# A last stage reordered: expert numbers read earlier, the third bias on GpSimd, and two weight products in three f32r passes

## The chip, the cores and the metric

The kernel runs on one core of one Trainium2 chip. The metric is the device time of one execution in microseconds; lower is better. Three runs of the kernel before took 1568.11, 1569.66 and 1570.8 us; the median, 1569.66, is the time before.

## The reference

`x` holds 128 graphs of 64 nodes with 256 features, 8192 tokens in all, with a dense 64x64 adjacency for each graph. Four blocks follow each other, each as `x = x + block(layernorm(x))`: a graph attention, a feed-forward block with the two best of 8 experts for each token, a graph network of three layers, and a feed-forward block that picks one of 16 experts for each graph. The last two are the last stage of the kernel and all that the change touches but for one preparation:

```python
def _gcn_layer(x, adj, W, b):
    support = jnp.einsum('bnf,fh->bnh', x, W)
    return jnp.einsum('bnm,bmh->bnh', adj, support) + b
x = relu(_gcn_layer(n2, adj, W1, b1)); x = relu(_gcn_layer(x, adj, W2, b2)); out = _gcn_layer(x, adj, W3, b3)

scores = softmax(jnp.mean(n3, axis=1) @ Wg + bg)       # n3: the layernorm of the sum behind the graph network
idx = jnp.argmax(scores, axis=-1)                      # one expert for each graph
y = jnp.einsum('bsd,bdo->bso', n3, We[idx]) + be[idx][:, None, :]
out = take(scores, idx)[:, None, None] * y
```

All of it is float32.

## The kernel before

Each engine has its own program, written out by hand (`blk.sync`, `blk.gpsimd`, `blk.scalar`, `blk.tensor`, `blk.vector`), and semaphores tie them together. An engine works through its program in order, so what stands behind a wait in a program waits too. 8192 tokens are 64 tiles of 128 tokens (two graphs); 4 tiles make a group, so there are 16 groups.

Three stages follow each other. The attention runs over the 16 groups up to about 310 us of the trace. The routed experts run over up to 142 tiles of rows, to about 1027 us; their products are made in three f32r passes (L1192): each operand is split into a rounded part "hi" (a copy into an fp32r tile) and a rest "lo", and hi x hi, hi x lo and lo x hi are added. The last stage (`stage_c` in each engine's program) takes a pipeline over the groups: in step n PE makes the graph network of group `g` = n, the transposes and the gate of `gp` = n - 1, and the expert product of `gl` = n - 2.

In the order of PE (`stage_c`, L1363): `aggregate1` (adjacency times the normed rows, L1258), the first half of `graph_expert` of `gl`, `layer1` (three f32r passes, L1269 to L1274), the second half of `graph_expert`, `n3_transposes` of `gp`, `support2` (rows times W2, f32, L1283), `graph_logits` of `gp`, `aggregate2`, `support3` (rows times W3, f32, L1313), `spread_gate` of `gp` (a product that brings gate and expert number to all partitions, L1347), `aggregate3`.

The expert's weights are not in SBUF: for each group 8 matrices of 256 KB are fetched. `take_gate` on DVE writes the expert numbers into `expert` (L1807), SP waits for that in `load_wsel` (L536), reads the 8 numbers one by one (L542) and issues a DMA for each (L544) into `wsel`, which has one buffer. `graph_expert` (L1359) waits for four of them in each half. POOL (GpSimd) waits for `expert` too, and gathers the experts' bias rows (`gather_be`, L745); it also gathers the routed experts' results of the group two steps ahead (`gather_y`, 8 indirect DMAs, L736) and does the small rsqrt steps of both norms. DVE does `add_b3` (third bias, L1751) and `add_x3` (L1759) at the end of a step, `finish` (output of `gl`, L1814 and L1820), `add_x2` (L1677), statistics, `graph_sum` (L1772) and the small operations of `graph_gate` (L1786 to L1798). ACT moves PSUM to SBUF and applies relu and norm. In SP's step stand, in this order: `load_adj_c`, `store_out`, `load_wsel`, `load_c`.

Of the kernel before, what the change touches and what calls it, by code (L numbers as in the profile page):

```python
# [98 lines left out]
def program(nc, x, adjT, maskT, wqkT, wv, wg0, bg0, w1, w3, w2, gw, gbT, gb3, wg1, bg1, we, be, const, out):  # L99
    ctx = ExitStack()  # L100
    with ctx:  # L101
# [30 lines left out]
        gw1_hi = sb("gw1_hi", [P, KD, D], F32R)  # L132
        gw1_lo = sb("gw1_lo", [P, KD, D], F32R)
# [45 lines left out]
        hsum = c(GT * D, "p (j n) -> p j n", j=GT)  # L179
        x3 = c(2 * GT * D, "p (s j n) -> p s j n", s=2, j=GT)  # L180
        n3T = c(GT * KD * P, "p (j k n) -> p j k n", j=GT, k=KD)
# [4 lines left out]
        agg_lo = w_lo[:, 0:KD * GT * P].rearrange("p (k n) -> p k n", k=KD)  # L186
        assert c.at <= 21504
# [56 lines left out]
        n3 = xg[:, 1]  # L244
# [9 lines left out]
        expert = sb("expert", [P, 2, GT], I32)  # L254

# [83 lines left out]
        gw1_hi_ready = sem("gw1_hi_ready")  # L339
        gw1_ready = sem("gw1_ready")  # L340
        wsel_in = [sem(f"wsel_in{pair}") for pair in range(2)]
        x2_in = [sem(f"x2_in{s}") for s in range(2)]
# [24 lines left out]
        x3_done = sem("x3_done")  # L367
# [10 lines left out]
        lg_exp = sem("lg_exp")  # L378
        spread_done = sem("spread_done")
# [29 lines left out]
        def _(sp):  # L409
# [97 lines left out]
            def load_c(g):  # L507
                wait(sp, x3_done, g.n - 1)
                sp.dma_start(x2[:, g.slot], tokens4(x1_dram, g.n)).then_inc(x2_in[g.slot], 16)
# [11 lines left out]
            straight(FI + 4, FI + 5, stage_f(1, 1))  # L521
            for par in range(2):
                load_c(At(0, par))
                load_adj_c(At(0, par))

            looped(sp, FI + 5, ITEMS, stage_f(1, 1))
# [7 lines left out]
            def load_wsel(g):  # L534
# [4 lines left out]
                sp.sem_inc(sp_held, 1)  # L539
                for j in range(GT):  # L540
                    for b in range(2):
                        e = sp.value_load(expert[b * NODES:b * NODES + 1, g.slot, j:j + 1],  # L542
                                          min_val=0, max_val=E1 - 1)
                        sp.dma_start(wsel[:, j, b], we[ds(e, 1), :, :].rearrange("e (k p) n -> p (e k) n", p=P)  # L544
                                     ).then_inc(wsel_in[j // 2], 16)
# [27 lines left out]
        def _(pool):  # L573
# [151 lines left out]
            def gather_y(g, part):  # L725

                wait(pool, x2_done, g.n - 1)
                pool.wait_ge(slots_copied, GROUPS + g.n)
                pool.sem_inc(pool_held, 1)
                copy_slots(g)  # L730
                pool.wait_ge(slots_copied, GROUPS + g.n + 1)
                pool.sem_inc(pool_held, 1)
                for j in range(GT):
# [14 lines left out]

            def norm2(g):
                rsqrt(g, mv1, mv3_done, ve1, ve3_done, rstd1, pow3_done, shift1, rstd3_done)  # L750

            def stage_c(nxt2, nxt, prev, part=0):
                def body(h, par):
                    if prev:
                        rsqrt(At(h, par, -1), mv2, mv4_done, ve2, ve4_done, rstd2, pow4_done, shift2, rstd4_done)
                    if nxt2:
                        gather_y(At(h, par, 2), part)
                    if nxt:
                        norm2(At(h, par, 1))
                    if prev:  # L760
# [7 lines left out]
            for par in range(2):  # L768
                gather_y(At(0, par), 0)
# [7 lines left out]
            norm2(At(0, 0))  # L777
            straight(0, 1, stage_c(True, True, False))
# [9 lines left out]
        def _(act):  # L788
# [132 lines left out]
            for s in range(2):  # L921
# [5 lines left out]
            act.activation(gw1_hi.rearrange("p k n -> p (k n)"), gw_sb[:, 0].rearrange("p k n -> p (k n)"),  # L927
                           ACT.Copy).then_inc(gw1_hi_ready, 1)
# [51 lines left out]
            def relu1(g, o):  # L980
                act.wait_ge(y1_mm, 2 * g.n + o + 1)
                act.activation(hT[:, o], bank[2 + o][:, :], ACT.Relu, bias=gbT_sb[:, 0, o:o + 1]
# [953 lines left out]
```

## Time and profile before

| what | before |
|---|---|
| median of three runs | 1569.66 us |
| the profiled execution, its own time | 1570.75 us |
| its span, first to last instruction | 1569.0 us |
| mean granted TensorE clock, share of full | 0.918 |
| busy share of the span: PE, PE weight loads, DVE, ACT, POOL | 84%, 71%, 48%, 37%, 41% |
| the last stage | about 1027 to 1569 us |

The profile is one execution. Busy shares are means over three stages with different limits; only rows of the last stage tell what an edit there is worth. In a timeline row the first number is the start in us from the start of the span, the second the length of the row, then engine, line, operation, tiles, sizes and how many instructions were merged; in brackets stands the idle time of the engine ahead of it and what ended it. A matmul of f32 operands stands as two instructions, so "x16" there are 8 matmuls.

### The profile page before, as it was taken

The page shows a single profiled execution, that of the slowest core. Times are in us where ns is not written, and L with a number is a line of the kernel's source. Part 1 is how long each engine was busy: PE and PEld are TensorE (multiplying, and loading weights), DVE is VectorE, ACT ScalarE, POOL GpSimd, SP SyncE. Part 2 cuts the span into 40 slices and gives each one's busy share as a digit, 9 for nine tenths or more (in the row PEclk, how much of TensorE's full clock was granted, in tenths as well). Part 3 has the DMA queues.
Part 4 walks back from the last instruction along what each step waited for, and adds up shares of the span by engine and source line. Part 5 has one row for each costly group of instructions (what it writes and reads, how often), then busy time and mean ns, then how long its engine had stood idle before and what let it go on. Part 6 is the DMA issues. An engine that isn't in the chain of part 4 may idle for free. (4 is left out here: it accounts for less than half of the span.)

```text
span 1569.0 us, 29251 instructions
## 1 busy us (share of the span) xinstructions
PE 1325.6 (84%) x7700; PEld 1120.1 (71%) x7701; DVE 754.3 (48%) x2063; ACT 575.5 (37%) x1193; POOL 642.1 (41%) x791
## 2 busy tenths in 40 slices
PE   6999787399998999999999999977767777667773
PEld 5888676288887888888888888865555555555651
DVE  2657744644343444444454444445454554545642
ACT  4877555133232333333323333343432333323330
POOL 2542266647777734412221240014444544545221
PEclk9999888599999999999999999998988889888996
DMA  8465254346667556424433441115455544555335
GB/s 251 136 186 166 88 176 157 127 135 214 203 211 214 189 173 180 134 94 134 136 90 97 130 120 53 47 36 143 125 149 162 169 140 124 154 166 161 110 97 144
DMA packets 182621, 224.46 MB, mean 143 GB/s; under 512 B 33584, under 2 KB 155312, under 8 KB 182576
## 3 DMA queue, kind: packets, MB, share of 16 engines
q1 hardware_dynamic: 140080, 121.16, 25.0%
q0 software_dynamic: 42496, 102.79, 22.5%
q8 instruction: 17, 0.28, 0.1%
q14 instruction: 28, 0.23, 0.1%
HBM read 159.40 MB, written 64.49 MB: 143 GB/s over the span
## 5 line engine op out<-in xcount | busy, mean ns | idle before, releaser
L938 ACT ACTIVATE hsT_hi<-bank 128x512 fp32r<-128x512 f32 x142 | 85.0, 598 | 398.7 <-PE bank L1216 398.7
L1359 PE MATMUL bank<-work 128*64 128x256 f32 x512 | 90.5, 516 | 123.8 <-DMA work<-in_we 123.8
L1702 DVE TENSOR_TENSOR work<-bank,work 128x512 f32<-128x512 f32 x142 | 98.3, 692 | 198.7 <-ACT work L933 99.7
L1192 PE MATMUL bank<-w_hi,xsT_hi 128*128 x568 | 191.7, 419 | 0.0
L1192 PE MATMUL bank<-w_lo,xsT_hi 128*128 x568 | 179.6, 398 | 0.0
L1192 PE MATMUL bank<-w_hi,xsT_lo 128*128 x568 | 176.7, 392 | 0.0
L1359 PEld LDWEIGHTS bank<-work 128*64 128x64 f32 x512 | 45.3, 182 | 158.7 <-issue 114.1
L581 POOL TENSOR_TENSOR ve<-mv,cst 128x4 f32<-128x4 f32 x64 | 13.1, 205 | 349.3 <-DVE mv L1413 348.7
L611 POOL DMA_INDIRECT xs_dram<-xg,slot_now x128 | 126.5, 988 | 51.7 <-issue 33.0
L1695 DVE TENSOR_TENSOR hsT_lo<-bank,hsT_hi 128x512 fp32r<-128x512 f32 x142 | 98.3, 692 | 102.0 <-ACT hsT_hi L938 102.0
L736 POOL DMA_INDIRECT work<-ys_dram,slot_now x128 | 125.5, 980 | 47.4 <-issue 34.1
L640 POOL TENSOR_TENSOR w_lo<-work,w_hi 128x1024 fp32r<-128x1024 f32 x48 | 113.6, 2384 | 42.7 <-issue 24.0
L633 POOL DMA_DIRECT2D w_hi<-in_w x48 | 35.8, 764 | 227.0 <-PE bank L1192 227.0
L1192 PEld LDWEIGHTS bank<-w_hi,xsT_lo 128*128 128x128 f32 x568 | 107.8, 190 | 25.6
L1192 PEld LDWEIGHTS bank<-w_lo,xsT_hi 128*128 128x128 f32 x568 | 108.1, 190 | 25.1
L933 ACT ACTIVATE work<-bank 128x512 f32<-128x512 f32 x142 | 85.0, 599 | 102.3 <-PE bank L1192 102.3
L745 POOL DMA_INDIRECT work<-in_be,expert x64 | 62.9, 982 | 123.1 <-DVE expert L1807 106.9
L826 ACT ACTIVATE work<-work,shift,rstd 128x256 f32<-128x256 f32 x192 | 99.3, 588 | 29.5 <-POOL shift L587 29.1
L1708 DVE COPY work<-bank 128x256 f32<-128x256 f32 x142 | 60.3, 425 | 99.1 <-PE bank L1192 99.1
L1192 PEld LDWEIGHTS bank<-w_hi,xsT_hi 128*128 128x128 f32 x568 | 97.8, 192 | 11.9
L1216 PE MATMUL bank<-cst,work 128*128 128x128 f32 x568 | 86.6, 276 | 12.9 <-POOLq L644 10.4
L1192 PEld LDWEIGHTS bank<-w_hi,hsT_hi 128*128 128x128 f32 x568 | 86.7, 189 | 15.0 <-issue 4.0
(174 smaller groups left out, 2712.0 us busy)
## 6 DMA issues: line engine op xcount, KB each, us to landing
work<-in_we SPq DMA_DIRECT2D x128, 256.0 KB, 4.4
work<-in_w POOLq DMA_DIRECT2D x48, 512.0 KB, 5.6
w_hi<-in_w POOLq DMA_DIRECT2D x48, 512.0 KB, 6.1
work<-xs_dram SPq DMA_DIRECT2D x142, 128.0 KB, 2.1
ys_dram<-work SPq DMA_DIRECT2D x142, 128.0 KB
work<-in_x SPq DMA_DIRECT2D x16, 512.0 KB, 3.8
x_dram<-work SPq DMA_DIRECT2D x16, 512.0 KB, 3.1
n_dram<-work SPq DMA_DIRECT2D x16, 512.0 KB, 3.3
```

The lines of the kernel that those rows point to most:

```text
L611: pool.indirect_dma_start(xs_dram[part], IndirectOffsetOnAxis(ap=at, axis=0), xg[:, q.slot, j], None).then_inc(scattered[q.slot], 16)
L640: pool.tensor_tensor(in_ring(w_lo, w, slot), w_raw[w], in_ring(w_hi, w, slot).bitcast(F32), ALU.subtract).then_inc(lo_done, 1)
L736: pool.indirect_dma_start(yg[:, g.slot, j, c], None, ys_dram[part], IndirectOffsetOnAxis(ap=at, axis=0)).then_inc(yg_in[g.slot], 16)
L745: pool.indirect_dma_start(beg[:, j], None, be, IndirectOffsetOnAxis(ap=expert[:, g.slot, j:j + 1].bitcast(U32), axis=0)).then_inc(beg_in[g ...
L826: return [act.activation(dst[:, j], src[:, j], ACT.Identity, scale=rstd[:, j:j + 1], bias=shift[:, j:j + 1]) for j in range(GT)]
L933: act.activation(g_sb[:, i.slot], bank[2 + i.slot][:, :], ACT.Gelu).then_inc(gelu_done, 1)
L938: act.activation(hsT_hi[:, i.slot], bank[0][:, :], ACT.Copy).then_inc(hsT_hi_ready, 1)
L1192: mm = pe.matmul(to, a[:, k * P:(k + 1) * P], w[:, ds(w_columns + k * n, n)], start=(a is hi and w is w_hi and k == 0), stop=(a is lo and ...
L1216: mm = pe.transpose(bank[0][:, k * P:(k + 1) * P], h_sb[:, i.slot, k * P:(k + 1) * P], ident)
L1359: mm = pe.matmul(bank[6 + pair][half, j * D:(j + 1) * D], n3T[:, 2 * pair + j, k, half], wsel[:, 2 * pair + j, b, k], start=(k == 0), stop ...
L1695: dve.tensor_tensor(hsT_lo[:, i.slot], bank[0][:, :], hsT_hi[:, i.slot].bitcast(F32), ALU.subtract).then_inc(hsT_ready, 1)
L1702: dve.tensor_tensor(h_sb[:, i.slot], bank[4 + i.slot][:, :], g_sb[:, i.slot], ALU.mult).then_inc(h_done, 1)
```

## The change

- `support2` and `support3` are made in three f32r passes. ACT copies each half of the relu's output into `hT_hi` (`hi_h`), DVE makes the rest `hT_lo` (`lo_hT`), and all three weight matrices are split instead of the first alone. `support3` comes in two calls, and into banks 2 and 3.
- The step is reordered: PE begins with `layer1`; `aggregate1` of the next group stands behind `support3`; the halves of `graph_expert` stand behind `layer1` and behind `aggregate2`; `graph_logits` stands between the halves of `support3`.
- DVE writes the expert numbers into `picked` as soon as the argmax is known; SP reads them there and no longer from `expert`, and loads the two halves in two calls, each when the half of `wsel` is free. On SP `load_c` moves ahead of `store_out` and `load_wsel`.
- The third bias is added to `x2` by GpSimd (`add_b3`, one pass over the group); DVE adds the last layer's result from PSUM to that in two halves. `gather_y` is halved around `norm2`.
- The rows of `x1` go to a buffer of their own (`x1c`, one), `n3T` has two slots, `hsum` is gone.

The core of the diff:

```diff
-                sp.wait_ge(expert_ready, g.n + 1)
-                wait(sp, out_mm, 2 * g.n)
-                for j in range(GT):
+                if pair == 0:
+                    sp.wait_ge(picked_ready, g.n + 1)
+                wait(sp, out_mm, 2 * g.n - 1 + pair)
+                for j in (2 * pair, 2 * pair + 1):
                     for b in range(2):
-                        e = sp.value_load(expert[b * NODES:b * NODES + 1, g.slot, j:j + 1],
+                        e = sp.value_load(picked[row:row + 1, g.slot, 0:1], min_val=0, max_val=E1 - 1)
...
             def stage_c(nxt2, nxt, prev, last):          # SP
                     if nxt:
                         load_adj_c(At(h, par, 1))
+                    if nxt2:
+                        load_c(At(h, par, 2))
                     if last:
                         store_out(At(h, par, -2))
                     if prev:
-                        load_wsel(At(h, par, -1))
-                    if nxt2:
-                        load_c(At(h, par, 2))
+                        load_wsel(At(h, par, -1), 0)
+                        load_wsel(At(h, par, -1), 1)
...
+            def add_b3(g):                                # POOL
+                pool.wait_ge(n2_done, g.n + 1)
+                pool.tensor_tensor(x2[:, g.slot], x2[:, g.slot],
+                                   gb3_sb[:, :].unsqueeze(1).to_broadcast([P, GT, D]), ALU.add
+                                   ).then_inc(b3_added, 1)
...
                     if nxt2:                              # POOL, stage_c
-                        gather_y(At(h, par, 2), part)
+                        gather_y(At(h, par, 2), range(0, 2), part)
                     if nxt:
                         norm2(At(h, par, 1))
+                    if nxt2:
+                        gather_y(At(h, par, 2), range(2, GT), part)
+                    if nxt:
+                        add_b3(At(h, par, 1))
                     if prev:
                         gather_be(At(h, par, -1))
...
-            act.activation(gw1_hi.rearrange("p k n -> p (k n)"), gw_sb[:, 0].rearrange("p k n -> p (k n)"),
+            act.activation(gw_hi.rearrange("p l k n -> p (l k n)"), gw_sb.rearrange("p l k n -> p (l k n)"),
...
+            def hi_h(g, layer, k):                        # ACT
+                act.wait_ge((h1_ready, h2_ready)[layer], 2 * g.n + k + 1)
+                act.activation(hT_hi[:, k], hT[:, k], ACT.Copy).then_inc(hT_hi_ready, 1)
...
+            def support(to, layer, g, j):                 # PE
+                for n, (a, w) in enumerate(((hT_hi, gw_hi), (hT_hi, gw_lo), (hT_lo, gw_hi))):
+                    if n == 2 and j == 0:
+                        pe.wait_ge(hT_ready, 4 * g.n + 2 * layer)
+                    for k in range(KD):
+                        mm = pe.matmul(to[:, j % 2 * D:(j % 2 + 1) * D], a[:, k, j * P:(j + 1) * P], w[:, layer, k],
+                                       start=(n == 0 and k == 0), stop=(n == 2 and k == KD - 1))
+                return mm
...
+            def lo_hT(g, layer, k):                       # DVE
+                dve.wait_ge(hT_hi_ready, 4 * g.n + 2 * layer + k + 1)
+                dve.tensor_tensor(hT_lo[:, k], hT[:, k], hT_hi[:, k].bitcast(F32), ALU.subtract
+                                  ).then_inc(hT_ready, 1)
...
                 link(dve.tensor_scalar(lg_s[:, 1:2], lg_s[:, 1:2], -1.0, float(E1), ALU.mult, ALU.add))
+                dve.tensor_copy(picked[:, g.slot], lg_s[:, 1:2]).then_inc(picked_ready, 1)
```

The order of a step afterwards: PE `layer1(g)`, `graph_expert(gl, 0)`, `support2(g)`, `n3_transposes(gp)`, `aggregate2(g)`, `graph_expert(gl, 1)`, `support3(g, 0)`, `graph_logits(gp)`, `support3(g, 1)`, `aggregate1(g1)`, `spread_gate(gp)`, `aggregate3(g)`. DVE `stats_x3(gp)`, `lo_hT(g, 0)` twice, `finish(gl, 0)`, `add_x2(g1)` twice, `stats_x2(g1)`, `lo_hT(g, 1)` twice, `graph_sum(gp)`, `finish(gl, 1)`, `graph_gate(gp)`, `lo_agg1(g1, 0)`, `take_gate(gp)`, `add_x3(g, 0)`, `lo_agg1(g1, 1)`, `add_x3(g, 1)`. ACT relu and copy of both halves, `norm_x3(gp)`, `copy_s2` twice, `copy_n3T` twice, relu and copy of both halves, `norm_x2(g1)`, `exp_lg(gp)`, `copy_s3` twice, `hi_agg1(g1)` twice.

## Rows read from the trace of the kernel before

**Rows 1.** Groups by line, 1071 to 1500 us: busy, mean ns, idle before, releaser.
```profile
L1359 PE MATMUL bank<-work 128*64 128x256 f32 x416 | 73.2, 513 | 96.8 <-DMA work<-in_we 96.8
```
**Rows 2.** Stretches: length, busy PE, PEld, DVE, ACT, POOL, clock, DMA share, GB/s.
```profile
1270.00:1277.50 7.50, 0.00 (x1) 0.00 (x1) 3.09 (x11) 0.60 (x1) 4.85 (x8) 0.69 0.85 218
1277.50:1283.00 5.50, 5.50 (x21) 3.28 (x22) 1.56 (x3) 0.00 (x0) 4.03 (x5) 0.50 0.96 304
...
1082.88:1535.09 452.21, 329.26 (x1805) 249.04 (x1805) 229.68 (x668) 157.30 (x306) 193.14 (x269) 0.87 0.50 143
```
**Rows 3.** Timeline of PE in one step of the last stage.
```profile
1277.50 3.68 PE L1359 MATMUL bank<-work 128*64 128x256 f32 x16 [7.50 <-DMA work<-in_we]
...
1284.97 1.95 PE L1359 MATMUL bank<-work 128*64 128x256 f32 x16
1286.85 1.10 PE L1333 MATMUL bank<-cst,xg 128*128 128x128 f32 x8
1287.78 3.62 PE L1283 MATMUL bank<-gw_sb,work 128*128 128x256 f32 x16
...
1291.52 0.71 PE L1292 MATMUL bank<-work 128*128 128x128 f32 x4
...
1292.63 1.06 PE L1300 MATMUL bank<-work 128*128 128x128 f32 x8
```
**Rows 4.** Timeline of DVE in the same step.
```profile
1286.96 0.69 DVE L1814 TENSOR_TENSOR work<-bank,work 128x512 f32<-128x512 f32 x1 [1.17 <-PE bank L1359]
1287.69 0.88 DVE L1820 SCALAR_TENSOR_TENSOR work<-work,gate 128x256 f32<-128x256 f32 x2
1288.66 1.28 DVE L1772 TENSOR_REDUCE m_T<-work 128x8 f32<-128x512 f32 x2
...
1293.44 0.13 DVE L1786 SCALAR_TENSOR_TENSOR lg<-bank,bg_sb 8x16 f32<-8x16 f32 x1
...
1294.70 0.14 DVE L1794 TENSOR_SCALAR lg_s<-lg_s 8x1 f32<-8x1 f32 x1
...
1299.23 0.15 DVE L1807 CAST expert<-bank 128x4 int32<-128x4 f32 x1
```
**Rows 5.** Timeline of PE: the first, the eighth and the fifteenth first-half expert product.
```profile
1082.88 0.69 PE L1359 MATMUL bank<-work 128*64 128x256 f32 x2 [9.47 <-DMA work<-in_we]
...
1309.95 0.69 PE L1359 MATMUL bank<-work 128*64 128x256 f32 x2 [7.22 <-DMA work<-in_we]
...
1535.09 5.17 PE L1359 MATMUL bank<-work 128*64 128x256 f32 x28 [8.73 <-DMA work<-in_we]
```
**Rows 6.** Timeline of PE in the routed experts' stage: f32r matmuls, 256 columns.
```profile
906.02 0.64 PE L1192 MATMUL bank<-w_hi,hsT_hi 128*128 x4
906.50 0.64 PE L1192 MATMUL bank<-w_lo,hsT_hi 128*128 x4
```
**Rows 7.** Groups by line, 1071 to 1500 us, as in the first group.
```profile
L1759 DVE TENSOR_TENSOR work<-work 128x1024 f32<-128x1024 f32 x14 | 17.2, 1225 | 0.5
...
L992 ACT ACTIVATE work<-bank,gbT_sb 128x512 f32<-128x512 f32 x26 | 16.0, 663 | 0.0
```
**Rows 8.** Single lines, whole span: count, ns min/median/max, first and last start, form.
```profile
L927 ACT ACTIVATE gw_hi<-gw_sb x1: 629/629/629, 304.2 to 304.2; 128x512 fp32r<-128x512 f32 x1
...
L1730 DVE TENSOR_TENSOR gw_lo<-gw_sb,gw_hi x1: 681/681/681, 792.6 to 792.6; 128x512 fp32r<-128x512 f32 x1
...
L640 POOL TENSOR_TENSOR w_lo<-work,w_hi x48: 2330/2392/2410, 44.5 to 918.8; 128x1024 fp32r<-128x1024 f32 x48
```
**Rows 9.** SP's queue: one load of 8 matrices, and the landing times of L544.
```profile
1300.67 9.71 SPq L544 DMA_DIRECT2D work<-in_we  x8
...
DMA to landing us min/median/max: 2.6/4.4/7.6
```
**Rows 10.** Timeline of POOL: one gather of bias rows.
```profile
1301.69 0.95 POOL L745 DMA_INDIRECT work<-in_be,expert  x1 [0.30 <-issue]
```
**Rows 11.** Timeline of ACT behind its weight split at 304 us.
```profile
312.00 0.38 ACT L943 ACTIVATE xsT_hi<-bank 128x256 fp32r<-128x256 f32 x1 [7.13 <-PE bank L1184]
```

More of the change, by code:

```diff
@@ L722, in _, with gather_y @@
                 prepare(q, q - E0, q % 2)
[L725 to L733, printed above, removed]
+            def gather_y(g, tiles, part):
+                if tiles[0] == 0:
+                    wait(pool, x2_done, g.n - 1)
+                    pool.wait_ge(slots_copied, GROUPS + g.n)
+                    pool.sem_inc(pool_held, 1)
+                    copy_slots(g)
+                    pool.wait_ge(slots_copied, GROUPS + g.n + 1)
+                    pool.sem_inc(pool_held, 1)
+                for j in tiles:
                     for c in range(2):
@@ L777, in _ @@
             norm2(At(0, 0))
+            add_b3(At(0, 0))
             straight(0, 1, stage_c(True, True, False))
@@ L1025, in body @@
                     if cur:
-                        copy_s2(g, 0)
-                        copy_s2(g, 1)
+                        relu2(g, 0)
+                        hi_h(g, 1, 0)
+                        relu2(g, 1)
+                        hi_h(g, 1, 1)
+                    if nxt:
+                        norm_x2(g1)
                     if prev:
@@ L1358, in graph_expert, with stage_c @@
                             half = slice(b * NODES, (b + 1) * NODES)
-                            mm = pe.matmul(bank[6 + pair][half, j * D:(j + 1) * D], n3T[:, 2 * pair + j, k, half],
+                            mm = pe.matmul(bank[6 + pair][half, j * D:(j + 1) * D], n3T[:, g.slot, 2 * pair + j, k, half],
                                            wsel[:, 2 * pair + j, b, k], start=(k == 0), stop=(k == KD - 1))
                 mm.then_inc(out_mm, 1)
-            def stage_c(cur, prev, last):
+            def stage_c(nxt, cur, prev, last):
                 def body(h, par):
-                    g, gp, gl = (At(h, par, d) for d in (0, -1, -2))
+                    g1, g, gp, gl = (At(h, par, d) for d in (1, 0, -1, -2))
                     if cur:
-                        aggregate1(g)
+                        layer1(g)
                     if last:
@@ L1370, in body @@
                     if cur:
-                        layer1(g)
-                    if last:
-                        graph_expert(gl, 1)
+                        support2(g)
                     if prev:
@@ L1376, in body @@
                     if cur:
-                        support2(g)
+                        aggregate2(g)
+                    if last:
+                        graph_expert(gl, 1)
+                    if cur:
+                        support3(g, 0)
                     if prev:
@@ L1380, in body @@
                     if cur:
-                        aggregate2(g)
-                        support3(g)
+                        support3(g, 1)
+                    if nxt:
+                        aggregate1(g1)
                     if prev:
@@ L1837, in body @@
                         add_x2(g1, 0)
+                        add_x2(g1, 1)
+                        stats_x2(g1)
+                    if cur:
+                        lo_hT(g, 1, 0)
+                        lo_hT(g, 1, 1)
+                    if prev:
+                        graph_sum(gp)
                     if last:
@@ L1840, in body @@
                     if prev:
-                        graph_sum(gp)
+                        graph_gate(gp)
                     if nxt:
-                        add_x2(g1, 1)
-                        stats_x2(g1)
+                        lo_agg1(g1, 0)
                     if prev:
-                        graph_gate(gp)
                         take_gate(gp)
                     if cur:
-                        add_b3(g)
-                        add_x3(g)
+                        add_x3(g, 0)
+                    if nxt:
+                        lo_agg1(g1, 1)
+                    if cur:
+                        add_x3(g, 1)
                 return body
```

173 lines of the change are left out of this document (88 added, 85 removed).

## The prediction

> **What bounds the kernel now.** I read the view of instructions by line first, limited to the last stage, because every edit but one small one lies there. PE's only large wait in it is at the expert matmul L1359: 96.8 us of idle time over 13 steps, ended by the load of the expert weights [rows 1]. The stretches say what that wait does besides. In 1270.00 to 1277.50 PE is idle while the DMA engines are 0.85 busy; in the 5.50 us behind it PE works at a granted clock of 0.50, that is at 1.2 of its two levels 1.2 and 2.4 GHz [rows 2].
>
> The timelines of one step give the loop. From the first expert matmul (1277.50) PE goes on with the rest of its step until DVE writes `expert` (1299.38) [rows 3, 4], which is 21.9 us. From `expert` to the next expert matmul (1309.95) pass 10.6 us of loading, and PE has run out of work 7.22 us before it ends [rows 4, 5]. Together 32.45 us. The whole stage agrees: from the first to the fifteenth first-half expert matmul, 1082.88 to 1535.09, there are 14 steps of 32.3 us [rows 5]. So a step costs what lies on PE and DVE between "weights here" and "expert number known", plus a load. Work that is moved out of this loop into the load's time is free until PE no longer waits.
>
> **The change part by part.** I walk the new step with time 0 at the first expert matmul.
>
> Expert half 0, at the low clock as now: 3.7 [rows 3]. Then `support2`, now 24 f32r matmuls instead of 8 f32 ones. The same shape (128x128 weights, 256 columns, three passes) stands in the stage before: four matmuls start every 0.48 us, 0.12 each [rows 6], so 24 x 0.12 = 2.9. The f32 form took 3.6 (1287.78) [rows 3]. With 0.3 for the tail of the low clock it ends at 6.9. `n3_transposes` 0.93 (1286.85 to 1287.78), `aggregate2` 2.17 (1291.52 to 1292.63, and 1.06), which ends at 10.0; expert half 1 at the full clock 1.95, to 11.9 [rows 3].
>
> Beside half 1 ACT and DVE make the split of layer 2's output: two `relu2` of 0.66, and behind each a copy `hi_h`, which is the form of L927, 0.63 [rows 7, 8]. The first relu starts behind the first half of `aggregate2`, at 9.15; the four in a row end at 11.75. Then `lo_hT`, the form of L1730, 0.68 [rows 8], to 12.45. `graph_sum` follows on DVE, 1.28, to 13.75; `finish(gl, 1)`, 0.69 and 0.88, to 15.35 [rows 4]. The first half of `support3` (12 x 0.12 = 1.4) and the logits of PE lie beside this. The gate up to the expert number takes 1293.44 to 1294.84, 1.4 [rows 4], and the new copy `picked` 0.15 as the cast L1807 does [rows 4]. The number is known at 17.0, where before it took 21.9. What left the loop: `layer1`, the second half of `support3`, `spread_gate`, the rest of the gate and `take_gate`. What came in: two ACT copies, `lo_hT`, the copy `picked`, and `finish(gl, 1)`, which now stands ahead of the gate on DVE.
>
> The load itself is the same 8 DMAs. SP issues one each 1.33 us (8 in 9.71) [rows 9], and half 0 needs four. SP's queue is reordered: `load_c` now stands ahead of `store_out` and the load, and waits for `add_x2` (about 7.3 in the new step), `store_out` for `finish(gl, 1)` (15.35); both are issued before 17.0. So I keep 10.6 for the load, as in this step. Its bounds: four issues (5.4) plus the shortest landing, 2.6, or the longest, 7.6 [rows 9], that is 8.0 to 13.0.
>
> The new period is 17.0 + 10.6 = 27.6, against 32.3: 4.7 less. In the load's time PE does what was taken out. PE is now busy 329.26 / 14 = 23.5 in a step [rows 2], less twice 3.6 - 2.9 is 22.1; of 27.6 that leaves 5.5 idle, nearly 5 of it in front of half 0, against 7.2 to 7.5. I keep the low clock on half 0 therefore; a shorter idle with the full clock would take 3.7 - 1.95 = 1.7 and the 0.3 off the loop, too, 2.0.
>
> GpSimd: `add_b3` comes to it, one pass over 128x1024; its subtraction of that size, L640, took 2.39 [rows 8]. Its step is busy 193.14 / 14 = 13.8 [rows 2], with gaps of 0.30 around each of 12 gathers [rows 10] 3.6, some 1.5 of other gaps: 18.9, with `add_b3` 21.3. That is under 27.6, so it costs nothing. Queued behind it is `gather_be`, then the rsqrt and half of `gather_y` of the next step. If the period fell to about 23, this queue would be the next to be late. Halving `gather_y` around `norm2` lets `norm2` run four gathers, 5.0, earlier: behind `add_x2` and the statistics of DVE, at about 11 to 13 in the new step. The other four gathers then run to 18.0 and `add_b3` to 20.4.
>
> DVE: off two `add_b3` of 0.69 (the form of L1814) and one `add_x3` of 1.23; on two `add_x3` of 0.69, four `lo_hT` of 0.68 and `picked`: +1.6 on 229.68 / 14 = 16.4 [rows 2, 4, 7, 8]. ACT: +4 x 0.63 = 2.5 on 157.30 / 14 = 11.2 [rows 2, 8]. Both stay under the period; what of them lies in the loop is counted above.
>
> Outside the steady steps: the weight split is over three matrices. On ACT it is 1.1 to 1.3 longer, in front of a wait of 7.13 for PE [rows 11], which hides it. On DVE it stands in the middle of the expert stage ahead of work that PE needs: two more times 0.55 (L1759's 1024 columns are 0.55 longer than L1730's 512) [rows 7, 8], +1.1. The step that leads to the first load gains what a later one gains, 4.7. At the end, with no next group, the order is that of before; I count nothing.
>
> Sum: 15 x 4.7 = 70.5, less 1.1, is 69.4 saved. The profiled execution took 1570.75, so 1501.3; it stands 1.1 above the median, 1569.66, so 1500.
>
> A rule against this change: all 48 runs of L640 lie within the row's 2.33 to 2.41 us [rows 8], but no DVE instruction with two SBUF inputs ran beside one of them, so the row can't show a port in dispute. The Trainium skill, "SBUF — State Buffer", section "Who interferes with whom", states that a VectorE instruction with two SBUF inputs and a GpSimd instruction that reads SBUF block each other for the whole instruction, whichever issues second. By the row `add_b3` is free; by that rule it may hold up `lo_hT`, `finish` or `add_x2` (case B below).
>
> **The rivals.**
> A. The load hides nearly whole. `gather_be` now starts after `add_b3`, at 20.4 and so 3.4 behind `picked`, instead of straight behind `expert`, so the first weights may land alone. With 8.0 for the load the period is 25.0; if PE then keeps its clock, 23.0, where GpSimd's 21.3 and PE's 22.1, less the 2.0 of the low clock, come near. Time: 1500 - 15 x 2.6 = 1461 at 25.0, and 1431 at 23.0. Against it: landings of 4.4 in the median [rows 9].
> B. `add_b3` (2.39) and a DVE instruction in the loop get in each other's way in each step: period 30.0, time 1500 + 15 x 2.4 = 1536. Against it: in the walk `add_b3` runs at 18.0 to 20.4, when DVE is at PSUM-fed work (`take_gate`, `lo_agg1`, `add_x3`).
> C. Slower than before: transfers bunch. In the load the DMA engines are already 0.85 to 0.96 busy at 218 to 304 GB/s [rows 2]. Now `store_out` (0.5 MB) is issued 1.6 ahead of the load, and the second half of `gather_y` (0.5 MB) just before it. If both go ahead of the weights at 218 GB/s the load is 4.8 longer: 15.4, period 32.4, no gain. From there each further 0.5 MB ahead of them (the next `gather_be` or x1 rows) is 2.4 x 15 = 36: with one, 1574 + 36 = 1610. It decides from a load of 15.3. For it: the busy share. Against it: before, `gather_be` was issued in the same 10.6.
> D. The change doesn't do what it says: three passes are not cheaper because each needs its own weights, and a weight load lasts 0.19. At 0.19 a matmul one and a half supports in the loop cost 36 x 0.07 = 2.5 more: period 30.1, 1538. Against it: the spacing of 0.12 of just this shape [rows 6].
>
> **How the numbers follow.** Forecast, period 26 to 30, 0.70; A (23 to 26) 0.14; B 0.05; C 0.09, of which 0.02 within the bound and 0.07 above; D 0.02. Predicted: 1500. The load's bounds alone give 1461 to 1536. Taking a part of A in on the low side, 1455 to 1535 leaves about 0.07 below and 0.13 above. Faster by over 0.2% (about what a measurement of this kernel can tell from no change): 0.70 + 0.14 + 0.05 + 0.02 = 0.91. Within: 0.02. Slower: 0.07.
>
> **What would show it.** Right: first-half expert matmuls 27 to 28 us apart, each still ended by the weights' DMA, with 4 to 5 us of idle PE before it; `support2` matmuls 0.12 apart; `picked` about 17 behind the expert matmul and the weights 10 to 11 behind `picked`. Wrong: PE's largest wait in the stage at another line (then A, and the engine named there sets the step); an `add_b3` or `lo_hT` that lasts much longer than 2.4 or 0.68 (B); weights 13 or more behind `picked` (C); matmuls of the supports 0.19 apart (D). What would break the sum itself is a gate that comes later than 17: everything DVE does between the expert matmul and the gate enters the period one to one.

## The result, and the profile after

| what | before | after |
|---|---|---|
| median of four runs | 1569.14 us | 1492.63 us (1487.67 to 1496.28) |
| ratio, 95% interval | | 0.9509 [0.9478, 0.9541] |
| profiled execution, its span | 1570.75, 1569.0 us | 1487.67, 1485.7 us |
| mean granted TensorE clock | 0.918 | 0.938 |
| first, fifteenth first-half expert matmul | 1082.88, 1535.09 | 1077.71, 1454.12 |
| mean of the 14 steps between them | 32.30 us | 26.89 us |
| expert matmul to number known, mean | 21.8 us | 19.0 us |
| number known to next expert matmul, mean | 10.7 us | 8.2 us |

Forecast were 1500 and a step of 27.6; both came close. The inside of the step did not: the number was to be known after 17.0 and the load to take 10.6. The number is `expert` in before and `picked` in after, and the last two rows are means of the first 13 of the 14 steps.

Instructions by line, 1071 to 1420 us of after, with columns as in [rows 1]: PE's wait for weights is down from 96.8 to 8.4 us in 13 steps, and an expert matmul instruction lasts 385 ns in the mean instead of 513.

```profile
L1395 PE MATMUL bank<-work 128*64 128x256 f32 x416 | 50.6, 385 | 8.5 <-DMA work<-in_we 8.4
```

The largest waits of the same stretch (engine and line, what it waited for: us in all, times, longest):

```profile
ACT work L848 <- POOL shift L596: 76.0, 13, 7.1
DVE work L1858 <- DMA work<-in_be,expert: 65.6, 13, 6.4
POOL ve L590 <- DVE mv L1455: 60.8, 13, 9.4
PEld bank L1319 <- DVE w_lo L1793: 49.6, 13, 5.0
PE bank L1319 <- DVE w_lo L1793: 47.0, 13, 4.8
```

The second is the one to notice. L1858 is `finish(gl, 0)`: it adds the bias rows that `gather_be` brings, and DVE stands 5.0 us a step until they land. In one step, the timeline of PE (start, length, line, [idle before it and what ended that]):

```profile
1263.89 1.95 PE L1395 MATMUL bank<-work 128*64 128x256 f32 x16 [0.80 <-DMA work<-in_we]
1265.77 0.51 PE L1319 MATMUL bank<-gw_hi,w_hi 128*128 128x256 f32 x2
1266.12 0.40 PE L1319 MATMUL bank<-gw_lo,w_hi 128*128 128x256 f32 x2
1266.35 0.40 PE L1319 MATMUL bank<-gw_hi,w_lo 128*128 128x256 f32 x2
...
1278.25 0.51 PE L1319 MATMUL bank<-gw_hi,w_lo 128*128 128x256 f32 x2 [3.27 <-DVE w_lo L1793]
...
1290.41 1.95 PE L1395 MATMUL bank<-work 128*64 128x256 f32 x16 [0.51 <-DMA work<-in_we]
```

DVE in the same step:

```profile
1269.99 0.69 DVE L1858 TENSOR_TENSOR work<-bank,work 128x512 f32<-128x512 f32 x1 [4.79 <-DMA work<-in_be,expert]
...
1276.93 1.26 DVE L1793 TENSOR_TENSOR w_lo<-work,w_hi 128x512 fp32r<-128x512 f32 x2
1278.11 1.27 DVE L1815 TENSOR_REDUCE m_T<-work 128x8 f32<-128x512 f32 x2
...
1280.84 0.15 DVE L1829 SCALAR_TENSOR_TENSOR lg<-bank,bg_sb 8x16 f32<-8x16 f32 x1
...
1282.30 0.14 DVE L1838 CAST picked<-lg_s 8x1 int32<-8x1 f32 x1
...
1285.06 0.15 DVE L1851 CAST expert<-bank 128x4 int32<-128x4 f32 x1
```

GpSimd in the same step, then SP's load:

```profile
1277.10 0.55 POOL L590 TENSOR_TENSOR ve<-mv,cst 128x4 f32<-128x4 f32 x1 [3.81 <-DVE mv L1455]
1277.73 1.36 POOL L592 TENSOR_TENSOR rstd<-ve,cst 128x4 f32<-128x4 f32 x1
...
1284.88 2.36 POOL L762 TENSOR_TENSOR work<-work,gb_sb 128x1024 f32<-128x1024 f32 x1
1287.41 0.96 POOL L755 DMA_INDIRECT work<-in_be,expert  x1 [0.17 <-issue]
...
1291.84 0.99 POOL L755 DMA_INDIRECT work<-in_be,expert  x1 [0.30 <-issue]
```

```profile
1283.87 8.52 SPq L552 DMA_DIRECT2D work<-in_we  x8
...
DMA to landing us min/median/max: 2.7/3.3/4.6
```

So there are two loops now, and they meet. The weights loop is the predicted one: expert matmul, gate, load. The other runs through GpSimd: the bias gather lets `finish(gl, 0)` go, behind which DVE has `add_x2` and the statistics; these let `norm2` go, behind which GpSimd has half of `gather_y`, `add_b3` and the next bias gather. The late DVE also makes PE wait in the middle of the step: that wait at L1319, 47.0 us in all, is now PE's largest in the stage. 1.37 us after it the clock falls. Stretches of after (columns as in [rows 2]): expert half 0, the wait for `lo_hT`, the rest of the first half of `support3`, and its second half, at 1.2 GHz.

```profile
1263.89:1265.77 1.88, 1.88 (x16) 1.09 (x16) 0.73 (x2) 0.59 (x1) 1.50 (x4) 1.00 0.94 307
1274.98:1278.25 3.27, 0.00 (x1) 0.01 (x1) 3.05 (x12) 0.00 (x0) 1.07 (x2) 1.00 0.40 132
1278.25:1279.62 1.37, 1.37 (x12) 1.15 (x12) 1.37 (x3) 0.00 (x0) 1.21 (x3) 0.98 0.00 0
1279.62:1282.35 2.73, 2.73 (x15) 2.73 (x13) 2.45 (x11) 2.67 (x7) 2.01 (x3) 0.50 0.19 45
```

### The profile page after: what moved, and what is told of

It is laid out like the page before. It is cut to its first block, busy times and chain, and to the rows that moved or that the text cites. A ratio compares the mean times of both kernels' runs of the same rounds, so it can differ in the third digit from the quotient of the medians.

```text
span 1485.7 us, 30002 instructions
## 1 busy us (share of the span) xinstructions
PE 1298.6 (87%) x7956; PEld 1120.1 (75%) x7957; DVE 779.0 (52%) x2127; ACT 614.4 (41%) x1257; POOL 690.6 (46%) x807
## 4 chain that ended last, share of the span: by engine, by line
PE 38%; POOL 13%; issue 9%; DVE 3%; DMA 3%; SPq 1%; ACT 0%; POOLq 0%; DVEq 0%
PE bank L1227 31%; POOL work L746 6%; PE bank L1251 3%; POOL work L755 2%; POOL rstd L592 2%; PE bank L1219 2%; DMA work<-in_be,expert 1%; DMA work<-in_we 1%; DVE work L1720 1%; PE bank L1319 1%; POOL ve L590 1%; POOL work L762 1%; SPq L551 1%; SPq L552 1%; DMA w_hi<-in_w 0%
## 5 line engine op out<-in xcount | busy, mean ns | idle before, releaser
L590 POOL TENSOR_TENSOR ve<-mv,cst 128x4 f32<-128x4 f32 x64 | 19.8, 309 | 189.4 <-DVE mv L1455 188.6
L1319 PE MATMUL bank<-gw_hi,w_lo 128*128 128x256 f32 x256 | 61.4, 327 | 47.0 <-DVE w_lo L1793 47.0
L1449 DVE BATCH_NORM_STATS2 st<-work 128x6 f32<-128x256 f32 x256 | 89.6, 411 | 10.9 <-DMA wv_sb<-in_wv 9.3
L1227 PE MATMUL bank<-w_hi,hsT_hi 128*128 x568 | 90.9, 283 | 4.4 <-DVE hsT_lo L1738 4.4
```

The source lines that it names most:

```text
L1227: mm = pe.matmul(to, a[:, k * P:(k + 1) * P], w[:, ds(w_columns + k * n, n)], start=(a is hi and w is w_hi and k == 0), stop=(a is lo and ...
L1319: mm = pe.matmul(to[:, j % 2 * D:(j % 2 + 1) * D], a[:, k, j * P:(j + 1) * P], w[:, layer, k], start=(n == 0 and k == 0), stop=(n == 2 and ...
L1449: ins = dve.bn_stats(st[:, j], src[:, j])
```

## The experiments

In the expectations, theory 1 says that the GpSimd loop, through the wait of `finish(gl, 0)`, holds the step of after; theory 2 that the weights loop does; theory 3 that `add_b3` on GpSimd blocks DVE. All of them in one table. The step is the start of the fifteenth first-half expert matmul less that of the first, by 14; "number" and "load" are the two parts of it as above; the last column counts how many of 14 first halves of the expert product took over 2.4 us, where the full clock gives 1.95 and the low one 3.68, so that some part of them ran at the low clock.

| kernel | ratio to before, 95% | step | number | load | halves over 2.4 us |
|---|---|---|---|---|---|
| before | 1 | 32.30 | 21.8 | 10.7 | 14 |
| after | 0.9509 [0.9478, 0.9541] | 26.89 | 19.0 | 8.2 | 0 |
| order_only | 0.9465 [0.944, 0.9489] | 27.04 | 18.4 | 8.8 | 2 |
| passes_only | 1.0462 [1.0436, 1.0489] | 36.93 | 26.4 | 10.8 | 14 |
| passes_only_2 | 1.0615 [1.0576, 1.0653] | 38.46 | 28.1 | 10.7 | 14 |
| half_load | 0.9371 [0.9341, 0.9402] | 25.72 | 18.8 | 7.3 | 0 |
| finish_late | 0.9472 [0.9436, 0.9507] | 26.48 | 17.4 | 9.2 | 9 |
| b3_on_dve | 0.9491 [0.9457, 0.9525] | 26.85 | 17.7 | 9.4 | 5 |
| finish_late_b3_on_dve | 0.9355 [0.931, 0.94] | 25.14 | 15.7 | 9.4 | 10 |
| gate_first | 0.9327 [0.9292, 0.9361] | 24.51 | 16.5 | 8.0 | 0 |
| late_number | 0.9694 [0.9642, 0.9747] | 29.28 | 19.0 | 10.3 | 14 |
| before_no_bias | 0.991 [0.9873, 0.9947] | 30.90 | 22.9 | 8.2 | 14 |
| after_no_bias | 0.9081 [0.9041, 0.9122] | 22.49 | 14.5 | 8.0 | 0 |
| gate_first_f32 | 0.9348 [0.9304, 0.9392] | 24.89 | 16.9 | 8.0 | 0 |

### Which half of the change does it

order_only is after with the layers' products in f32 as before:

```diff
-                for n, (a, w) in enumerate(((hT_hi, gw_hi), (hT_hi, gw_lo), (hT_lo, gw_hi))):
...
+                    mm = pe.matmul(to[:, j % 2 * D:(j % 2 + 1) * D], hT[:, k, j * P:(j + 1) * P],
+                                   gw_sb[:, layer, k], start=(k == 0), stop=(k == KD - 1))
...
-                        hi_h(g, 0, 0)
-                        hi_h(g, 0, 1)
...
-                        lo_hT(g, 0, 0)
-                        lo_hT(g, 0, 1)
```

> The changed kernel with support2 and support3 in f32 as before; hi_h and lo_hT are left out, so only the reordering, the early expert numbers and the bias on GpSimd are left of the change. By the prediction's walk the three passes take 0.7 and 0.35 off the loop and put 0.63 and 0.68 onto it, so the order alone should give the whole gain: 1480 to 1505. Theory 1 says the same, and a little less time is possible, because norm2 on GpSimd no longer runs beside lo_hT (its first two operations took 1.9 beside lo_hT, 1.25 elsewhere): period 26 to 27.5. If the passes were half of the gain: 1530.

Measured 1481.84 us, 0.9465: the whole gain of after is there without the passes.

passes_only is before with `hi_h` (there `split_h`), `lo_hT` and the three passes; `norm_x3` moves behind the second `relu1`, and `support3` waits for both copies, where in before it starts behind the first relu:

```diff
+                        split_h(g, 0, 0)
+                        relu1(g, 1)
+                        split_h(g, 0, 1)
...
-                                            gw_sb[:, 2, k], start=(k == 0), stop=(k == KD - 1))
+                    mm = support(bank[j // 2], 2, g, j)
```

> The kernel before with the three f32r passes in support2 and support3 (hi_h on ACT behind each relu, lo_hT on DVE), and nothing else of the change. Its loop of 32.3 us holds both supports whole: 2 x 0.7 less. The split for layer 2 hides beside the experts and the transposes; the one for layer 3 puts 0.63 + 0.63 + 0.68 in front of support3's last pass, of which the first pass hides 1 or so: about +0.8. Period 31.5 to 32.3, time 1557 to 1570. If the passes carry a good part of the gain: below 1540.

Measured 1637.78 us, 1.0462. That is 68 above the expected range. PE in one step of it:

```profile
1281.41 1.06 PE L1349 MATMUL bank<-cst,xg 128*128 128x128 f32 x8 [1.72 <-ACT xg L830]
...
1291.42 0.51 PE L1298 MATMUL bank<-gw_hi,w_hi 128*128 128x256 f32 x2 [3.81 <-ACT w_hi L993]
...
1293.47 0.63 PE L1298 MATMUL bank<-gw_hi,w_hi 128*128 128x256 f32 x2
1293.89 0.63 PE L1298 MATMUL bank<-gw_lo,w_hi 128*128 128x256 f32 x2
```

and ACT, whose queue holds the second relus and copies behind the exponential of the gate:

```profile
1288.59 0.21 ACT L1020 ACTIVATE lg_e<-lg_k 8x16 f32<-8x16 f32 x1 [2.64 <-DVE lg_k L1811]
```

The transposes wait 1.72 where they didn't [rows 3]. `support3` waits 3.81 for the second copy, 2.5 more than the 1.29 for the relu in the step of [rows 3], and then needs 4.74 (to 1296.16) where the f32 form took 3.65, because the clock has fallen: 0.43 for two matmuls instead of 0.24. Less the 0.7 that `support2` gains, 1.7 + 2.5 + 1.1 - 0.7 is 4.6, and the step is 4.6 longer. I had put the first wait down to my move of `norm_x3`, so passes_only_2 keeps it between the relus:

```diff
-                        relu1(g, 1)
-                        split_h(g, 0, 1)
                         norm_x3(gp)
+                        relu1(g, 1)
+                        split_h(g, 0, 1)
```

> The run passes_only had, beside the three passes, the norm of the third sum moved behind the second relu on ACT; here it keeps its place between the two relus. In passes_only the transposes waited 1.7 us for that norm and support3 3.8 us for the split, after which PE ran support3 at the low clock. If the move of the norm was the cause of the loss: period 32.3 or less, time 1555 to 1570. If the split in the old order is: period 34 to 36, time 1590 to 1625.

Measured 1663.27 us, 1.0615: worse again, and above the expected range, so it wasn't the move. In one of its steps the transposes wait 0.40 instead of 1.72, but `graph_logits` waits 1.66 for `graph_sum` and `support3` 4.64 for the copy. In both arrangements tried in the old order the split's copies lie on the way to the number, and cost more than TensorE saves.

### What holds the step of after

half_load fetches one of the two matrices of each tile and multiplies both graphs by it; half of the weights is left out:

```diff
-                    for b in range(2):
+                    for b in range(1):
...
-                pe.wait_ge(wsel_in[pair], 4 * 16 * (g.n + 1))
+                pe.wait_ge(wsel_in[pair], 2 * 16 * (g.n + 1))
```

> The changed kernel, but each pair of graphs of a tile takes the weights of the first graph's expert: four expert matrices are fetched for a group instead of eight (this leaves out half of the weight fetches and so gives other numbers in the output). Two issues of 1.3 us and 0.5 MB go from each half. Theory 1 (loop through the bias gather and GpSimd): nothing waits for these weights for long (8.4 us of PE's idle time in 13 steps), period 26.3 to 26.9, time 1483 to 1495. Theory 2 (loop through the weights): the load falls from 8.2 by two issues, 2.6, the period to about 24.3, time 1450 to 1460.

Measured 1466.57 us, between the two theories. PE no longer waits for weights, and the step is only 1.2 shorter: the weights loop isn't the only one.

finish_late moves `finish(gl, 0)` on DVE behind the statistics:

```diff
                     if last:
-                        finish(gl, 0)
                         add_x2(g1, 0)
...
                         stats_x2(g1)
+                    if last:
+                        finish(gl, 0)
```

> The changed kernel with one move on DVE: finish(gl, 0), which waits for the gathered bias rows, stands behind add_x2 and stats_x2 instead of ahead of them. Theory 1 (the changed kernel's step of 26.9 us is set by a loop through GpSimd: bias gather lands, finish, add_x2, stats_x2, norm2, second half of gather_y, add_b3, next bias gather): the wait of DVE for the gather, 5.0 us a step, leaves the loop, and the step falls until the next loop holds it: GpSimd's own queue (about 21 to 22.5) or the weights (E0 to picked some 14 to 15, load 8.2, so 22 to 23.5). Period 22 to 24.5, time 1492.6 - 15 x 2.4 to 4.9 = 1420 to 1457. Theory 2 (the step is still set by the loop through the expert weights, as in the prediction): the gate is no earlier by more than a few tenths, period 26.5 to 27, time 1486 to 1497.

Measured 1485.09 us: theory 1 fell in this form. The wait is gone, since only 3.9 us in two times are left of the 65.6, but the step is only 0.4 shorter:

```profile
DVE work L1858 <- DMA work<-in_be,expert: 3.9, 2, 2.3
```

DVE and GpSimd in two of its steps show one reason:

```profile
1226.55 2.94 DVE L1832 TENSOR_SCALAR lg_k<-lg,lg_s 8x16 f32<-8x16 f32 x1
...
1253.11 3.73 DVE L1864 SCALAR_TENSOR_TENSOR work<-work,gate 128x256 f32<-128x256 f32 x2
```

```profile
1227.08 2.38 POOL L762 TENSOR_TENSOR work<-work,gb_sb 128x1024 f32<-128x1024 f32 x1
...
1253.78 2.37 POOL L762 TENSOR_TENSOR work<-work,gb_sb 128x1024 f32<-128x1024 f32 x1
```

An instruction of 0.22 us takes 2.94 and ends with `add_b3` (1229.49 and 1229.46). From 1118 to 1411 us this is so in 11 steps, each time with one operation of the gate or of `finish`, in 9 of them ahead of `picked`. In after it is so once: there `add_b3` starts behind the gate (1284.88, where `picked` is written at 1282.44). The wait that was taken away had kept the two apart. By the Trainium skill, "SBUF — State Buffer", section "Who interferes with whom", VectorE instructions with two SBUF inputs and VectorE's two-port modes, which tensor_scalar can enter, take an exclusive port pair that they share with GpSimd, and the one that comes second blocks for the other's whole instruction. The trace agrees: the held ones are TENSOR_SCALAR, TENSOR_TENSOR and SCALAR_TENSOR_TENSOR with SBUF inputs, for 2.2 to 3.3 us. Which of the two came second the recorded starts don't tell, since the held one starts first.

Two more things take from the gain. The first is the clock, as in this first half:

```profile
1239.53 2.89 PE L1395 MATMUL bank<-work 128*64 128x256 f32 x16 [2.98 <-DMA work<-in_we]
```

9 of the 14 first halves take over 2.4 us, and the mean is 2.64 instead of 1.95. The second is the load, 9.2 instead of 8.2; the first bias gather is issued 3.1 us behind the number in the mean, where in after it is 4.6.

b3_on_dve puts the third bias on DVE, ahead of `lo_agg1`:

```diff
-                pool.wait_ge(n2_done, g.n + 1)
-                pool.tensor_tensor(x2[:, g.slot], x2[:, g.slot],
+                dve.wait_ge(n2_done, g.n + 1)
+                dve.tensor_tensor(x2[:, g.slot], x2[:, g.slot],
...
                     if nxt:
+                        add_b3(g1)
                         lo_agg1(g1, 0)
```

> The changed kernel with one part undone: the third bias is added on DVE (one pass over 128x1024 ahead of lo_agg1, 1.23 us, in a place where DVE waited 1.4 us for ACT) and no longer on GpSimd. Theory 1 (the step of 26.9 us runs round the loop bias gather, finish, add_x2, stats_x2, norm2, half of gather_y, add_b3, bias gather): 2.4 us leave the loop, until the loop through the weights holds at about 25.5 to 26: period 24.5 to 26, time 1455 to 1480. Theory 2 (only the loop through the weights): nothing or 1 us worse, period 26.9 to 28, time 1492 to 1510.

Measured 1485.31 us, missed: the number comes 1.3 earlier and the load takes 1.2 longer. The bias gather has come nearer to it (3.8 us behind the number instead of 4.6), which fits, but no run isolates this. finish_late_b3_on_dve joins the two edits:

```diff
                         stats_x2(g1)
+                    if last:
+                        finish(gl, 0)
...
+                        add_b3(g1)
                         lo_agg1(g1, 0)
```

> finish(gl, 0) behind stats_x2 as in the run finish_late, and the third bias on DVE. In finish_late a DVE operation of the gate or of finish lasted 2.2 to 3.3 us in 11 of 13 steps, each time beside the add_b3 of GpSimd. Theory 3 (the two engines held each other up there, and that took back most of what the move had gained): without add_b3 on GpSimd these operations last 0.16 to 0.5 again, E0 to picked falls from 17.6 to about 14.8, the period from 26.5 to 23.5 to 24.5, time 1435 to 1455. Theory 4 (they were late for another reason, such as the clock or the DMAs): they stay long and the time stays at 1480 to 1490, or gets worse by DVE's extra 1.2 a step.

Measured 1466.6 us: the number is known after 15.7 (17.4 in finish_late) and no operation of the gate lasts over 0.4 us, which bears theory 3 out in kind. The gain is less than expected: the load stays at 9.4, and 10 of the 14 first halves run at 1.2 GHz in part or whole (2.90 us in the mean). gate_first adds two moves to that: the gate ahead of `finish(gl, 1)`, and `store_out` between the halves of the load.

```diff
+                        load_wsel(At(h, par, -1), 0)
                         store_out(At(h, par, -2))
-                        load_wsel(At(h, par, -1), 0)
                         load_wsel(At(h, par, -1), 1)
...
+                        graph_gate(gp)
                         finish(gl, 1)
-                        graph_gate(gp)
```

> As finish_late_b3_on_dve, and the gate stands ahead of finish(gl, 1) on DVE; on SP the output's store stands between the two halves of the weight load, so that SP doesn't wait for finish ahead of the load. The expert number is known 1.6 us earlier, and the store's 0.5 MB no longer lie ahead of the weights. If the loop through the weights holds the step (theory 3), another 1.6 to 2 us a step go: period 21.5 to 23, time 1410 to 1435. If another loop holds by then (GpSimd's queue of some 21, or PE's 20 to 21 with the norm of the graph network's output), less: down to nothing, 1440 to 1450.

Measured 1461.97 us, 0.9327 of before, and so ahead of both kernels; less than I expected. Its waits, 1071 to 1420 us:

```profile
POOL work L756 <- DVE expert L1848: 77.4, 15, 15.1
...
DVE work L1855 <- DMA work<-in_be,expert: 31.0, 12, 7.6
...
PE bank L1360 <- ACT xg L839: 19.6, 14, 3.2
```

The bias gather now waits for `expert`, and DVE again for the bias rows. gate_first_f32 takes the three passes out of it, by the edit of order_only:

```diff
-                        lo_hT(g, 0, 0)
-                        lo_hT(g, 0, 1)
...
-                        lo_hT(g, 1, 0)
-                        lo_hT(g, 1, 1)
```

> The kernel gate_first with the layers' products in f32 again: no splits on ScalarE and DVE, 16 matmuls a layer of f32 instead of 24 of f32r; nothing is left out. In the kernel after the passes gave nothing (order_only 0.9465 against 0.9509). If the reason is that the split's operations on the busy engines cost what TensorE saves, the same holds here: within 8 us of gate_first's 1462. If TensorE's time counts now that the other loops are shorter, it is slower than gate_first by 1 to 2 us a step: 1478 to 1495.

Measured 1463.86 us, within 2 us of gate_first: here too the passes are worth nothing that can be seen.

### The two causes alone

late_number is after with the load issued on `expert`:

```diff
-                    sp.wait_ge(picked_ready, g.n + 1)
+                    sp.wait_ge(expert_ready, g.n + 1)
```

> The kernel after, but the queue that issues the weight loads waits for the broadcast tile `expert` instead of `picked` and reads the numbers there; nothing is left out. In the kernel after `expert` was written 2.8 us behind `picked` (282.30+0.14 against 1285.06+0.15 in the step at 1263.89). If the early number is worth its lead, the load starts 2.8 later and the step goes from 26.9 to 28.5 to 29.7, the time to 1517 to 1535. If the GpSimd loop alone holds the step and the weights loop has slack, the step stays at 26.9 to 27.5, under 1500.

Measured 1522.82 us, step 29.28, as expected, though its inside is not a load that simply starts 2.8 later. The number (now `expert`) is known after 19.0, as in after, since DVE's wait for the bias rows has gone; what grew is the load, 10.3, and the clock of the half behind it fell. SP and PE in one step:

```profile
1274.16 9.76 SPq L551 DMA_DIRECT2D work<-in_we  x8
```

```profile
1282.20 3.63 PE L1394 MATMUL bank<-work 128*64 128x256 f32 x16 [4.66 <-DMA work<-in_we]
```

with the bias gathers issued beside that load:

```profile
1275.59 0.96 POOL L754 DMA_INDIRECT work<-in_be,expert  x1 [0.17 <-issue]
```

Whether the gathers lengthen the load is tested in before, without them:

```diff
-                for j in range(GT):
-                    pool.indirect_dma_start(beg[:, j], None, be,
-                                            IndirectOffsetOnAxis(ap=expert[:, g.slot, j:j + 1].bitcast(U32),
-                                                                 axis=0)).then_inc(beg_in[g.slot], 16)
+                pool.sem_inc(beg_in[g.slot], GT * 16)
```

> The kernel before without the four gathers of the bias rows of each step; the bias tile holds zeros, so the experts' biases are left out of the output. The load from `expert` to the first expert matmul was 10.6 us in before and 8.2 in after. If the gathers, which in before run beside the load, make the difference, the load falls to 8.0 to 8.7 here and the step from 32.3 to 29.8 to 30.5, the time to 1533 to 1545. If not, load and time stay: 10.3 to 10.8, 1560 to 1568.

Measured 1549.44 us, above the 1533 to 1545 expected. The load falls from 10.7 to 8.2 as expected, and the landing of one weight DMA from 4.4 [rows 9] to 2.7:

```profile
DMA to landing us min/median/max: 2.5/2.7/3.1
```

The step falls by 1.4 only, since the number comes 1.1 later. DVE's wait for the rows of `x_dram`, ahead of `add_x2`, is 39.2 us in 11 times here and 18.1 in 12 in before, a stretch 80 us longer:

```profile
DVE work L1675 <- DMA work<-x_dram: 39.2, 11, 4.4
```

That fits the 1.1, but no run isolates it. after_no_bias is the same edit in after:

> The kernel after without the four gathers of the bias rows of each step; the bias tile holds zeros, so the experts' biases are left out of the output. It opens the GpSimd loop (bias gather, finish, add_x2, norm2, gather_y, add_b3, bias gather) at the gather, and takes the gathers from beside the load. If after is held by two loops that touch at the bias gather, both get shorter here: from the expert matmul to `picked` 18.9 falls by the 5.0 us wait of finish to 14 to 15.5, the load stays at 8 to 9, the step is 22 to 24.5 and the time 1420 to 1458. If something else holds after (the order of the instructions on DVE and ScalarE), the step stays over 26 and the time over 1475.

Measured 1422.42 us, 0.9081, at the fast end of what two loops were to give, with steps of 21.9 to 22.9. First halves of two neighbouring steps, and the number between them:

```profile
1254.42 0.87 PE L1393 MATMUL bank<-work 128*64 128x256 f32 x6 [1.21 <-DMA work<-in_we]
...
1277.22 0.87 PE L1393 MATMUL bank<-work 128*64 128x256 f32 x6 [1.38 <-DMA work<-in_we]
```

```profile
1256.59 0.69 DVE L1856 TENSOR_TENSOR work<-bank,work 128x512 f32<-128x512 f32 x1 [1.27 <-PE bank L1393]
...
1268.92 0.14 DVE L1836 CAST picked<-lg_s 8x1 int32<-8x1 f32 x1
```

`finish(gl, 0)` now follows the expert matmul and `picked` comes 14.6 behind it. So the bias chain is what after pays for beside its weights loop: 4.4 us a step. The edit takes out both DVE's wait and the time of the four gathers on GpSimd, and doesn't divide the 4.4 between them.

## Why the prediction was right, and where it wasn't

**The bound.** Right for before. What was taken out of "weights here" to "number known" did come off the step. order_only shows that none of it comes from the passes; late_number, that the early number, with what follows from it for load and clock, is worth 2.4 us a step of it. For after it is half of the truth: the bias chain holds the step, too.

**The signs named.** The prediction would be right with matmuls 27 to 28 apart, 4 to 5 us of idle PE ahead of each, `picked` about 17 and the weights 10 to 11 behind it. The step is just short of that, and the matmuls of `support2` do start 0.12 apart; the other three signs didn't come (0.80, 19.0, 8.2). Its first sign of being wrong did: PE's largest wait stands at another line, L1319, ended by `lo_hT`. So the time was right, and the step behind it only in part.

**The time to the number: 17.0 predicted, 19.0 measured.** The single terms hold: `graph_sum` 1.27 (1.28), `finish(gl, 1)` 0.68 and 0.90 (0.69, 0.88), gate and copy 1.6 (1.55), `lo_hT` 0.68, `support2` matmuls 0.12 apart. Without the low clock, which the walk put at 2.0, it gives 15.0, and after_no_bias shows 14.5. What the walk left out is a wait: it let DVE go through `finish(gl, 0)` at once and never asked when the bias rows land. It said itself that `gather_be` would now start behind `add_b3` at 20.4 (23.5 in the step above: 1287.41 less 1263.89), and drew the consequence for the weights only, not for the reader of what it brings. That failed step is +5.0 on DVE, 4 on the number. (The 0.3 for the tail of the low clock was too small besides: by [rows 2] the low clock goes on for 1.8 us behind the half, which at half speed costs 0.9. In after it fell away with the low clock.)

**The load: 10.6 predicted, 8.2 measured.** The wrong value was taken within the stated bounds, 8.0 to 13.0. The cause is that of rival A: with the bias gathers behind the first half of the load, its weights land nearly alone. before_no_bias shows that they made the difference. By the Trainium skill, "DMA: Bandwidth & Descriptors", section "SWDGE vs HWDGE vs iDMA", each DMA engine goes round-robin between the queues that GpSimd's and SP's issues feed. The landing times of before and before_no_bias fit that, 4.4 with the gathers beside and 2.7 without; they don't show the turns themselves.

**The clock.** That PE would be idle for nearly 5 and half 0 stay at the low clock was wrong: 0.80 of idle and 1.95 for the half. That took 2.0 off.

**The sum.** The walk without the low clock and with the measured load would have given 15.0 + 8.2 = 23.2, rival A's 23.0, and 1431; the bias wait adds 4.0. That is 27.2, the mean of the 13 steps; over all 14 it is 26.9. So the total stands (27.6 against 26.9) by luck: three misses cancel, -2.4 of load, -2.0 of clock, +4.0 of wait. Of the 83.3 by which the span is shorter, 75.8 are in 14 steps (65.8 predicted), 5.2 ahead of the first half (4.7) and 2.3 behind the fifteenth (none). The weight split on DVE is 1.07 longer (1.1).

**The three passes.** The walk took 0.7 off for `support2`, and put two copies and a `lo_hT` on the way to the number; it never said that this leaves no gain in the loop. order_only and gate_first_f32 show none, and passes_only a loss of 4.6 in the old order: `hi_h` and `lo_hT` stand on ACT and DVE, in the way of the number, and the time that TensorE saves isn't the one that ends last.

**`add_b3` on GpSimd "costs nothing".** Taking it off GpSimd again gains nothing by itself: b3_on_dve has a step of 26.85. But the argument was wrong. GpSimd's work, put at 21.3 with its gaps (in after it is busy for 238.52 / 14 = 17.0 without them), does stay under the period, but the sum of an engine's work says nothing of a loop that runs through it: GpSimd waits for DVE and DVE for GpSimd.

**The rivals.** B's mechanism is real (finish_late), but in after the gate is over when `add_b3` starts; it had been put aside for the right reason. It comes when `finish(gl, 0)` moves. C (whose 1574 should be 1572 by its own terms) didn't come: `store_out` and `gather_y` ahead of the load leave it at 8.2. D is out: two `support2` matmuls start every 0.24 us.

**What stays open.** gate_first has a step of 24.5 where after_no_bias has 22.5, still with the bias rows on its way; a kernel that gathers them by another queue or a step later wasn't tried. Of the 5.4 us that a step fell, late_number accounts for 2.4 and b3_on_dve for none; no run divides the rest among the moves of matmuls, the load in two calls and `load_c`. Nor does a run show why the load takes 8.8 in order_only, with the first gather 4.9 behind the number.

## What to carry to other kernels

When a transfer's issue is moved, follow both its effects: what it no longer collides with, and who reads what it brings. Add up loops, not engines: a queue that is idle a fifth of the time can still hold a step through a wait that goes there and back. Before a cheaper matmul is paid for with copies on other engines, look whether TensorE's time ends last; here it didn't, and in the old order the passes with their copies cost 4.6 us a step. And where a forecast of the sum comes out, compare its terms as well: here three of them were wrong.

## What the runs showed of the hardware

- A DVE instruction on 8x16 elements, 0.22 us by itself, takes 2.9 us beside a GpSimd TENSOR_TENSOR of 2.38; it started 0.53 ahead of that one's recorded start and ended with it (finish_late). In after, a DVE TENSOR_TENSOR with one input in PSUM keeps its 0.69 us in the middle of such an instruction (L1802 at 1286.12).
- It goes the other way, too. In after the first two GpSimd instructions of `norm2` take 0.55 and 1.36 us while `lo_hT` (1276.93, 1.26) runs on DVE, and so in all 13 steps from 1071 to 1420 us; in order_only, without `lo_hT`, they take 0.20 and 1.04.
- Four gathers of bias rows beside a weight load lengthen it by 2.5 us (10.7 against 8.2), as before and before_no_bias show.
